# DLRM interactions and top MLP: 11 tables by one-hot products and 15 gathered, with one list of interleaved steps

### Which function is being tuned?

```python
e = jnp.stack([tbl_0[ids[:, 0]], ..., tbl_25[ids[:, 25]]], axis=1)      # 2048 x 26 x 128
all_vecs = jnp.concatenate([dense_proj[:, None, :], e], axis=1)         # 2048 x 27 x 128
interactions = jnp.einsum('bnd,bmd->bnm', all_vecs, all_vecs)
rows, cols = np.triu_indices(27, k=1)
z = jnp.concatenate([dense_proj, interactions[:, rows, cols]], axis=1)  # 479 columns
h = jnp.concatenate([z, r_dense_proj], axis=1)                          # 607 columns
h = jnp.maximum(h @ W_top1 + b_top1, 0.0)                               # 512
h = jnp.maximum(h @ W_top2 + b_top2, 0.0)                               # 256
y = h @ W_top3
```

### What was edited?

It is a new kernel for the same computation. Eleven tables are selected instead of nine: three steps of three tables with 1000 rows (eight chunks each) and one of two with 1250 rows (ten chunks). Fifteen are gathered, in four groups of four or three. All engines follow one unrolled list, PLAN, without a hardware loop; every selection is cut into two halves with other steps between. The selection steps use two pairs of banks in turn; there is one bank for transposes, emptied by ScalarE alone, and one for the towers, except in the last pair. The ids are compared as int32, three tables of 256 samples in one instruction, their runs 260 elements apart, in four one-hot slots. Products are stored and packed per tile instead of per pair, and the last tile has a tower of its own. The ids to be compared, the dense rows, the pair weights and the small columns reach the kernel already reordered, so the transposes and the trip of the ids through HBM that the kernel before has at its start are gone. The scratch for dynamic DMA descriptors is set to 4096.

```diff
-SELECTED = [4, 13, 14, 15, 17, 18, 19, 20, 21]
-CHUNKS = 8
-SELECTIONS = [[k for k in (q, q + 1) if k < NSEL] for q in range(0, NSEL, 2)]
+STEPS = [([4, 13, 14], 8), ([15, 17, 18], 8), ([19, 20, 21], 8), ([16, 26], 10)]
+SEL_P = 125
+NSEL = sum(len(fs) for fs, _ in STEPS)
+STEP_AT = [sum(len(fs) for fs, _ in STEPS[:q]) for q in range(len(STEPS))]
+WIDEST = max(len(fs) for fs, _ in STEPS)
+SPREAD_PITCH = COLS + 4
+SPREAD_SLOTS = 3
+HOT_SLOTS = 4
+PAIR_CHUNKS = sum(n for _, n in STEPS)
+CHUNK_AT = [sum(n for _, n in STEPS[:q]) for q in range(len(STEPS))]
-GROUPS = [(1, 1, 3), (5, 1, 4), (9, 1, 4), (22, 1, 4), (16, 10, 2)]
+GROUPS = [[1, 2, 3, 5], [6, 7, 8, 9], [10, 11, 12, 22], [23, 24, 25]]
+NGROUPS = len(GROUPS)
+NGATHER = sum(len(g) for g in GROUPS)
+SLOT_OF_GROUP = [sum(len(g) for g in GROUPS[:k]) for k in range(NGROUPS)]
+ORDER = [0] + [f for fs, _ in STEPS for f in fs] + [f for g in GROUPS for f in g]
+assert sorted(ORDER) == list(range(VECS))
+SEL_POS, GATHER_POS = 1, 1 + NSEL
-STEPS = ["select0", "group00", "select1", "group01", "select2", "group02", "split", "select3", "hidden1_0", "select4",
-         "group03", "group04", "hidden1_1", "products00", "group10", "hidden1_2", "group11", "products01", "group12",
-         "group13", "hidden1_3", "group14", "hidden2_0", "products10", "hidden2_1", "products11", "out"]
-MBANKS = 4
+UNITS = [(i, 0, COLS) for i in range(PAIRS - 1)] + [(PAIRS - 1, 0, P), (PAIRS - 1, P, COLS)]
+UNIT_USES = HC1 + HC2 + 1
+LAST_USES = (PAIRS - 1) * UNIT_USES
+DENSE_SLOTS = 3
+def plan():
+    out = [("select", 0, 0, 0), ("select", 0, 0, 1), ("select", 0, 1, 0), ("select", 0, 1, 1),
+           ("evict", 0, 0, 0), ("evict", 0, 1, 0), ("evict", 0, 0, 1), ("evict", 0, 1, 1)]
+    for i in range(PAIRS):
+        a, b, last = 2 * i, 2 * i + 1, i == PAIRS - 1
+        out += [("select", i, 2, 0), ("group", a, 0), ("select", i, 2, 1),
+                ("evict", i, 2, 0), ("evict", i, 2, 1)]
+        if i >= 2:
+            out += [("hidden2", i - 2, 0)]
+        out += [("select", i, 3, 0), ("group", a, 1)]
+        if i >= 2:
+            out += [("hidden2", i - 2, 1)]
+        out += [("select", i, 3, 1), ("evict", i, 3, 0), ("evict", i, 3, 1)]
+        out += [("group", a, 2)]
+        if i >= 2:
+            out += [("out", i - 2)]
+        out += [("group", a, 3)]
+        if i >= 1:
+            out += [("split", i - 1)]
+        out += [("products", a, 0), ("products", a, 1)]
+        if not last:
+            out += [("select", i + 1, 0, 0), ("group", b, 0)]
+            out += [("hidden1", i - 1, 0)] if i else []
+            out += [("select", i + 1, 0, 1), ("evict", i + 1, 0, 0)]
+            out += [("hidden1", i - 1, 1)] if i else []
+            out += [("group", b, 1), ("select", i + 1, 1, 0)]
+            out += [("hidden1", i - 1, 2)] if i else []
+            out += [("group", b, 2), ("select", i + 1, 1, 1), ("evict", i + 1, 1, 0),
+                    ("group", b, 3), ("products", b, 0), ("products", b, 1)]
+            out += [("hidden1", i - 1, 3)] if i else []
+            out += [("evict", i + 1, 0, 1), ("evict", i + 1, 1, 1)]
+        else:
+            out += [("group", b, 0)] + [("hidden1", i - 1, c) for c in range(HC1)] + [("group", b, 1)]
+            out += [("hidden2", i - 1, c) for c in range(HC2)] + [("out", i - 1), ("group", b, 2), ("split", i)]
+            out += [("hidden1", i, c) for c in range(HC1)] + [("hidden2", i, c) for c in range(HC2)] + [("out", i)]
+            out += [("group", b, 3), ("products", b, 0), ("products", b, 1), ("split", i + 1)]
+            out += [("hidden1", i + 1, c) for c in range(HC1)] + [("hidden2", i + 1, c) for c in range(HC2)]
+            out += [("out", i + 1)]
+    return out
+PLAN = plan()
+EVICTS = [step[1:] for step in PLAN if step[0] == "evict"]
...
-        ids_spread = sb("ids_spread", [P, 2, NSEL, P], f16)
-        onehot = sb("onehot", [P, CHUNKS, 2, COLS], f32r)
-        products_all = sb("products", [P, N_PER, 2, P])
-        bank_t = [bank(f"bank_t{k}") for k in range(2)]
-        bank_m = [bank(f"bank_m{k}") for k in range(MBANKS)]
+        spread = sb("spread", [P, SPREAD_SLOTS, WIDEST, SPREAD_PITCH], i32)
+        onehot = sb("onehot", [P, HOT_SLOTS, WIDEST * COLS], f32r)
+        products_all = sb("products", [P, N_PER, P])
+        bank_s = [bank(f"bank_s{k}") for k in range(4)]
+        bank_m = bank("bank_m")
+        bank_t = bank("bank_t")
+        def selected_bank(q, j):
+            return bank_s[2 * (q % 2) + j // 2], (j % 2) * COLS
+        def mlp_bank(use, width):
+            return (bank_m if use < LAST_USES else bank_s[use % 4])[:, 0:width]
+        def freed_by(use):
+            return use if use < LAST_USES else use - 3
...
+        @block.sync
+            def load_spread(u):
+                i, q = divmod(u, len(STEPS))
+                n = len(STEPS[q][0])
+                if u >= SPREAD_SLOTS:
+                    pi, pq = divmod(u - SPREAD_SLOTS, len(STEPS))
+                    sp.wait_ge(s_onehot, chunks_before(pi, pq) + STEPS[pq][1])
+                sp.dma_start(spread[:, u % SPREAD_SLOTS, 0:n, 0:COLS],
+                             ids_select[i:i + 1, STEP_AT[q]:STEP_AT[q] + n, :].to_broadcast([P, n, COLS])) \
+                    .then_inc(s_spread[u % SPREAD_SLOTS], 16)
+            def pack(t):
+                sp.wait_ge(s_g_act, 2 * t + 2)
+                sp.wait_ge(s_g_dve, 2 * t + 2)
+                if t >= 2 and t % 2 == 0:
+                    sp.wait_ge(s_packed_lo, t // 2)
+                for n in range(len(PLACED)):
+                    if t < TILES - 1 or n in LAST_BY_SP:
+                        pack_part(sp, t, n).then_inc(s_pack, 16)
...
+        @block.gpsimd
+            pool.wait_ge(s_ids, 16)
+            for t in range(TILES):
+                for g, features in enumerate(GROUPS):
+                    if t >= 2:
+                        pool.wait_ge(s_t, (t - 2) * NGROUPS + g + 1)
+                    for j, f in enumerate(features):
+                        pool.indirect_dma_start(
+                            out=gathered[:, t % 2, SLOT_OF_GROUP[g] + j, :], out_offset=None, in_=tables[f - 1][:, :],
+                            in_offset=bass.IndirectOffsetOnAxis(ap=ids_all[:, t, f - 1:f], axis=0)) \
+                            .then_inc(s_gath[t % 2][g], 16)
...
+        @block.tensor
+            def select(i, q, half):
+                features, chunks = STEPS[q]
+                if half == 0:
+                    if i > 0 or q >= 2:
+                        before = (i, q - 2) if q >= 2 else (i - 1, q + 2)
+                        pe.wait_ge(s_ev, evicted(*before, 1))
+                    if i == 0:
+                        pe.wait_ge(s_hi, STEP_AT[q] + len(features))
+                        pe.wait_ge(s_lo, STEP_AT[q] + len(features))
+                for c in range(half * chunks // 2, (half + 1) * chunks // 2):
+                    number = chunks_before(i, q) + c
+                    pe.wait_ge(s_onehot, number + 1)
+                    for j in range(len(features)):
+                        hi, lo, _, _ = table_of(STEP_AT[q] + j)
+                        dst, at = selected_bank(q, j)
+                        first_in_bank = at == 0
+                        for part in (hi, lo):
+                            last = nc.tensor.matmul(dst[:, at:at + COLS], part[0:SEL_P, c * D:(c + 1) * D],
+                                                    onehot[0:SEL_P, number % HOT_SLOTS, j * COLS:(j + 1) * COLS],
+                                                    start=part is hi and c == 0 and first_in_bank,
+                                                    stop=part is lo and c == chunks - 1, skip_group_check=True)
+                    last.then_inc(s_sel, 1)
+            def group(t, g):
+                u = t * NGROUPS + g
+                if u == 0:
+                    pe.wait_ge(s_ident, 1)
+                if u >= 1:
+                    pe.wait_ge(s_t_act, u)
+                n = len(GROUPS[g])
+                pe.wait_ge(s_gath[t % 2][g], 16 * n * (t // 2 + 1))
+                for j in range(n):
+                    last = nc.tensor.transpose(bank_t[:, j * P:(j + 1) * P],
+                                               gathered[:, t % 2, SLOT_OF_GROUP[g] + j, :], ident[:, :])
+                last.then_inc(s_t, 1)
+            def multiply(t, h):
+                i, s = divmod(t, 2)
+                if h == 0:
+                    pe.wait_ge(s_t_act, (t + 1) * NGROUPS)
+                    pe.wait_ge(s_ev, evicted(i, 3, s))
+                if t >= 1:
+                    pe.wait_ge(s_g_act, 2 * t + h - 1)
+                    pe.wait_ge(s_g_dve, 2 * t + h - 1)
+                for r in range(GRAM_ROWS):
+                    for j in range(4):
+                        b = s * P + h * 64 + j * GRAM_ROWS + r
+                        last = nc.tensor.matmul(bank_g[h][32 * j:32 * j + N_PER, r * N_PER:(r + 1) * N_PER],
```

(182 more changed lines are left out.)

657 lines of the change are left out of this document (151 added, 506 removed).

### What does the profiler show before the change?

One profiled execution on the slowest core, in us unless ns is written; L12 is line 12 of the kernel. 1 busy time (PEld: TensorE's weight loads), 2 busy tenths in 40 slices (PEclk: granted clock), 3 DMA queues, 4 the chain that ended last, 5 costly groups with the idle time before them and its releaser, 6 DMA issues.

```text
span 401.6 us, 14623 instructions
## 1 busy us (share of the span) xinstructions
PE 336.9 (84%) x6083; PEld 309.4 (77%) x6083; DVE 234.2 (58%) x477; ACT 162.2 (40%) x284; POOL 286.9 (71%) x287
## 2 busy tenths in 40 slices
PE   0189759993899985899899995999899999997697
PEld 0179649983799974899699874998689979996576
DVE  2599667852477562674767562873767566753210
ACT  2256434542334442254434442344334454444212
POOL 5887778777777777777777777777777777775120
PEclk9999958996799997799999998899999999998859
DMA  7799423232232314213232323213232313221110
GB/s 202 233 273 244 135 52 77 52 113 54 56 75 62 111 46 82 68 50 114 53 78 60 111 52 76 67 47 114 55 78 58 109 49 76 64 54 41 24 19 1
DMA packets 17428, 34.00 MB, mean 85 GB/s; under 512 B 6191, under 2 KB 10125, under 8 KB 17257
## 3 DMA queue, kind: packets, MB, share of 16 engines
q0 software_dynamic: 8960, 17.91, 17.2%
q1 hardware_dynamic: 7803, 12.86, 12.2%
q10 hardware_dynamic: 622, 2.59, 2.5%
HBM read 30.19 MB, written 0.05 MB: 75 GB/s over the span
## 4 chain that ended last, share of the span: by engine, by line
PE 48%; POOL 24%; issue 14%; DMA 6%; ACT 4%; DVE 2%; SPq 1%; DVEq 0%; POOLq 0%; ACTq 0%
POOL gathered L313 24%; PE bank_m L368 20%; PE bank_g L481 9%; PE bank_m L392 6%; PE bank_m L383 5%; PE bank_t L464 4%; DMA products<-in_tbl 3%; PE bank_m L376 2%; PE bank_m L399 1%; DMA ids_scratch<-packed 1%; ACT vecs L509 1%; DMA gathered<-in_tbl,ids_all 1%; PE bank_m L435 1%; DVE vecs L707 1%; PE bank_m L447 1%
## 5 line engine op out<-in xcount | busy, mean ns | idle before, releaser
L313 POOL DMA_INDIRECT gathered<-in_tbl,ids_all x272 | 281.4, 1035 | 84.9 <-issue 80.2
L368 PE MATMUL bank_m<-onehot,table_hi 125*128 125x256 f32 x576 | 149.3, 297 | 23.1 <-DVE onehot L691 14.2
L368 PE MATMUL bank_m<-onehot,table_lo 125*128 125x256 f32 x576 | 145.6, 290 | 1.0 <-issue 1.0
L691 DVE TENSOR_SCALAR onehot<-ids_spread,row_number 125x512 fp32r<-125x512 f16 (+1 forms) x320 | 132.9, 473 | 22.7 <-PE bank_m L368 16.9
L368 PEld LDWEIGHTS bank_m<-onehot,table_hi 125*128 125x128 f32 x576 | 115.1, 200 | 25.2 <-issue 25.0
L368 PEld LDWEIGHTS bank_m<-onehot,table_lo 125*128 125x128 f32 x576 | 115.3, 200 | 0.0
L509 ACT ACTIVATE vecs<-bank_m 128x256 f32<-128x256 f32 x72 | 44.6, 726 | 95.9 <-PE bank_m L368 95.9
L734 DVE COPY products<-bank_g 26x416 f32<-26x416 f32 x64 | 37.7, 588 | 63.9 <-PE bank_g L481 63.3
L481 PE MATMUL bank_g<-vecs 128*26 128x26 f32 x4096 | 56.0, 195 | 13.2 <-issue 9.5
L481 PEld LDWEIGHTS bank_g<-vecs 128*26 128x26 f32 x4096 | 46.1, 106 | 26.6 <-issue 21.5
L707 DVE COPY vecs<-bank_t 128x512 f32<-128x512 f32 (+2 forms) x40 | 41.5, 1038 | 35.3 <-PE bank_t L464 34.8
(11 more groups left out here) (43 smaller groups left out, 163.7 us busy)
## 6 DMA issues: line engine op xcount, KB each, us to landing
ids_spread<-ids_scratch SPq DMA_DIRECT2D x8, 576.0 KB
gathered<-in_tbl,ids_all POOLq DMA_INDIRECT x272
products<-in_tbl SPq DMA_DIRECT2D x6, 448.0 KB
products<-in_tbl ACTq DMA_DIRECT2D x3, 448.0 KB
vecs<-in_r_dense_proj ACTq DMA_DIRECT2D x1, 1024.0 KB, 12.0
packed<-products SPq DMA_DIRECT2D x7, 128.0 KB
packed<-products SPq DMA_DIRECT2D x7, 90.0 KB
w_sb<-in_W_top SPq DMA_DIRECT2D x1, 512.0 KB
```

The lines of the kernel that those rows point to most:

```text
L313: pool.indirect_dma_start(out=gathered[:, s, SLOT_OF_GROUP[g] + j, :], out_offset=None, in_=tables[f][:, :], in_offset=bass.IndirectOffset ...
L368: last = nc.tensor.matmul(bank_of(i, f"table{k}")[:, 0:COLS], part[0:SEL_P, k, c * D:(c + 1) * D], onehot[0:SEL_P, c, h, :], start=part is ...
L691: nc.vector.tensor_scalar(onehot[0:SEL_P, c, 0:n, :].rearrange("p k (s b) -> p k s b", s=2), ids_spread[0:SEL_P, :, k:k + n, :].rearrange( ...
```

### How fast was the old version?

| what | before |
|---|---|
| time, median of 3 runs | 402.47 us (400.93 to 403.58) |
| the profiled execution's own time | 403.42 us |
| its span | 401.6 us |
| mean granted clock of TensorE | 0.928 |
| TensorE (PE) busy | 336.9 us, 84% |
| VectorE (DVE) busy | 234.2 us, 58% |
| ScalarE (ACT) busy | 162.2 us, 40% |
| GpSimd (POOL) busy | 286.9 us, 71% |
| chain that ended last | PE 48%, POOL 24%, issue 14%, DMA 6%, ACT 4% |
| GB/s in the first four of 40 slices | 202, 233, 273, 244 |
| read from HBM | 30.19 MB |

### What was predicted before the run?

TensorE was to become the bound: 44 to 45 us per pair plus some 6 of waits, a period of 50. Start 48, pairs 40 and 46, five of 50, 24, then 45 gave 453 us, taken as 440, range 410 to 466.

### Faster or slower?

The kernel now needs 25.4% more time.

The kernel after the change takes 504.05 us (median of 4 runs, 502.10 to 505.12), the one before 401.70 us (400.11 to 403.58) beside it. The ratio is 1.254, 95% interval 1.247 to 1.261: slower by a quarter, about 102 us. 440 us was forecast, with a range of 410 to 466. The ratios leave disturbed executions out; where an experiment had some, its median still holds them.

The account below looks back on a forecast made before the run.

Parts of the forecast that it names:

- its last term: After half of the last pair: 45 us for the rest, in which the towers run almost alone.
- the five full pairs: Pairs after the two without a full tower: five periods of 50 us each.
- The period of a pair: Per pair: TensorE needs 44 to 45 us and becomes the bound; with some 6 us of waits, 50.
- 6 us of waits for stores: TensorE per pair: 2 to 3 us before each tile's grams, 1.7 us before the third selection; some 6 us.
- The clock was taken as full: TensorE's selection: 32 matmuls take 3.83 us at full clock, so selection goes from 17.3 to 22.1 us per pair.
- The start: Before the first pair's third selection: 11 tables loaded and split first, loads ending near 38 us, that selection starting near 48.
- the first two pairs: Pairs without a full tower, after the start: 40 and 46 us.
- The discount: On the whole sum: waits added serially, probably a little high, so 440 us was taken instead of 453.
- The other side: Whole kernel: waits hide, TensorE at full clock, 44 us per pair, selection by 20 us; ends near 395. Faster by over 1%: 0.12.
- The forecast's 0.6 to 0.9 us: VectorE's 768-wide one-hot writes: about 0.6 to 0.9 us against TensorE's 0.72 per chunk, costing little except in the first pair.

### Why the prediction had the direction right and the size wrong

The forecast was 440 us, slower because TensorE would become the bound; the kernel took 504.05 us for 401.70 before. The direction and the bound were right. What failed is the sum: its last term, 45 us from the first products of the last pair to the end, measured 65.4; the five full pairs were 13 us short; and 13 us were taken off without a ground.

**The main cause, shown.** The change moves the limit from GpSimd's gathers (34 per pair at about 1.27 us, 43 us) to one in-order stream of steps on TensorE that takes 52.5 us per pair, with waits for ScalarE in it, and that has more to do alone at both ends. GpSimd idles 104.1 us waiting for TensorE. The kernel before, its first small matmuls of the products and its last ones:

```profile
L481 PE MATMUL bank_g<-vecs x512: 184/222/243, 45.1 to 61.8; 128*26 128x26 f32 x171
...
379.14 0.30 PE bank_g L481 x5
```

and the kernel after:

```profile
72.14 2.30 PE bank_g L377 x137
...
476.64 0.77 PE bank_g L377 x38
```

Up to the first products the kernel after is 27 us later (72.1 for 45.1), from there to the last ones 71 us longer (405.3 for 334.3), and behind them 4 us (25.9 for 22.2); that is the whole difference of the two spans, 101.7 us.

Removing work shows that each part is on the path. With eight of ten chunks of the two added tables left out the kernel took 474.9 us, 29 less; with ScalarE storing a quarter of the samples 489.3 in the median and 484.2 at the least, 15 to 20 less; with one tower for the last pair instead of two of half width 491.1, 11 to 13 less; with six of eleven tables not loaded 498.1, 2 to 6 less. All four together took 429.6 us, ratio 1.074 to the kernel before, 72 to 75 less, and they add as stretches of one stream do. These are not shares of the 102 us: the kernel before also stores its vectors and loads nine tables. Only the added chunks and the second half tower are work that the change itself brought.

**The period of a pair was right to 5%.** The forecast said 44 to 45 us of TensorE work and 6 us of waits for stores, 50 in all. The trace has 43.4 us of work, 6.4 us of waits and 2.9 us of "issue" inside the products (two pieces, 1.08 and 1.80 us), 52.7 in one period and 52.5 on average. That the work agrees is in part luck: selection took 23.8 us where 22.1 were taken at full clock, and the other matmuls 19.6 where 22.9 were taken, from a window that held 607 of the small matmuls of the products instead of the 512 of a pair. The term that was missing is the 2.9 us. Sixteen such waits come to 20.9 us in the whole kernel; the kernel before had seven, 9.5 us, and its page showed them. What releases them no run here has shown.

**The clock was taken as full.** The mean granted clock was 0.886, and 0.928 in the kernel before. Groups of 24 selection matmuls that take 2.9 to 3.1 us at full clock took 5.21 us at 100 us (granted clock 0.50), 4.06 at 123, 4.34 at 279 and 4.53 at 385 us. Over pairs 1 to 6 such groups add some 8 us, by my estimate from the chain's rows; no run separates this.

**The start was too short by 7 us, the first two pairs by 10.** The forecast had the third selection at 48 us; it started at 54.9. The loads ended at 38.2 us as forecast, but VectorE compares only four chunks ahead of its last eight splits, and the next twelve chunks then took 0.93 us each, instead of TensorE's 0.72 at full clock. Two limits came out alike there: VectorE takes 0.93 us for a comparison, and TensorE, which had stood still for 17.7 us, ran the first 22 of 72 matmuls at a granted clock of 0.50, 0.213 us each. No run separates the two. The first pairs took 45.2 and 50.8 us where 40 and 46 were taken: the same unforecast pieces, in the second the 2.1 us that its first selection lost at half clock, and in the first 2.3 us in which VectorE prepares the dense and pair weights ahead of a comparison. Moving twelve comparisons forward, with the splits behind, started the third selection 6 us earlier but gave 502.3 us, no gain clear of the noise: the chain then waited for ids, which came in at 26.6 us while the tables were loading, and the third selection itself ran at a granted clock of 0.50 and took 5.49 us instead of 3.13.

**The end was too short by 20 us: this term was mis-sized most.** Behind the first products of the last pair the forecast had 45 us; it took 65.4. The forecast does not say how the 45 were made up. The tower of the pair before took 13 us there (440.7 to 453.9): it ran on one bank, each step waiting for ScalarE's 0.48 us. Two towers of half width followed. With one tower of full width instead, the kernel was 11 to 13 us faster, so one half tower cost nearly what a whole one does; the other 7 to 9 us of the miss stay open.

Two things make a half tower as dear as a whole one here. The first layer costs the same at the same clock: nine matmuls of 128 columns took 1.81 us at a granted clock of 0.50, nine of 256 columns 1.92 us, and 1.08 at 1.00. And the half towers stayed at 0.50, while the whole tower of the kernel with one last tower began at 0.50 and was at 1.00 four microseconds later. The second layer, in plain float32, does take half the time for half the columns at one clock (0.22 us each for 128 columns, 0.47 for 256 in the kernel before, both at 0.50), but at 1.00 the 256 columns took 0.23. The Trainium skill, in "TensorE: Matmul & The Clock Gate", section "What's actually happening", says that half rate is the default and activity lifts it. The trace agrees as to the two levels; but TensorE was busy for 9.65 of the 9.70 us from 456.9 to 466.6 us, and for 8.87 of 8.90 from 486.6 on, and the clock stayed at 0.50 all the while. What kept it there no run shows.

**The discount was not founded.** The forecast's own sum was 453 us, and 13 us were taken off because waits added up serially were "probably a little high". The waits came out 0.4 us per pair higher. The 503.3 us of the trace divide, like the forecast, into 54.9 us up to the first pair's third selection, then 45.2, 50.8, five times 52.5, 24.3 for half of the last pair (24 forecast) and 65.4; against the terms of the 453 (48, 40, 46, 250, 24 and 45) the misses are 7, 5, 5, 13, none and 20. The range was set around the discounted number, and all misses went one way because each term counted work and the foreseen waits, but none for half clock and none for the waits of "issue".

**The other side did not come.** The forecast's other case, that the waits hide behind the interleaved steps and selection starts by 20 us, gave 395 us. TensorE did start its first four chunks at 19.8 us, but then waited until 42 us, and 6.4 us of waits stayed in each pair.

### What carries over to other kernels?

Taking work from the engine that sets the pace pays only up to the slack of the next one: here GpSimd had to lose 5 us per pair, and TensorE, 2 us behind, got 4 us more plus 6 us of waits. When one engine follows a list of steps, look at each step's last store before it and what that engine does in between; a wait of 1 to 2 us, three or four times per period, is as dear as the added matmuls. Before a batch is cut in half to shorten the end, measure whether half the columns take half the time, and at which granted clock the halves run, and add up a forecast as it stands instead of discounting it.

### What did the runs show of the hardware?

- Fp32r is the type of the operands of the selection and of most of the first layer. Such matmuls of 128 and of 256 columns cost nearly the same at half clock: 0.201 us each (1.81 us for nine) and 0.213 us (1.92 for nine). At full clock only 256 columns were seen, 0.12 us each. Plain float32 matmuls did halve: at half clock 0.218 us each for 128 columns (3.49 us for 16) and 0.466 for 256 (3.73 us for eight, in the kernel before).
- In the first layer of a half tower TensorE worked for 9.65 of 9.70 us (456.9 to 466.6 us) without its granted clock rising from 0.50.
- A comparison of 768 int32 elements costs VectorE twice one of 512, not one and a half times. The groups by shape of the kernel after, 240 to 300 us (busy, mean ns):

```profile
L577 DVE TENSOR_SCALAR onehot<-spread,row 125x768 fp32r<-125x768 int32 x32 | 30.3, 1005 | 9.0 <-PE bank_s L347 8.9
...
L577 DVE TENSOR_SCALAR onehot<-spread,row 125x512 fp32r<-125x512 int32 x10 | 4.8, 488 | 4.3 <-PE bank_s L347 2.4 <-issue 1.9
```

  In busy time that is 0.95 us for three runs of 256 and 0.48 us for two, and 0.44 us for 512 elements of f16 in the kernel before. The Trainium skill, in "VectorE: DVE Perf Modes", section "What auto-detection actually checks", states that the mode of two elements per cycle through two ports wants the outermost dimensions of source and destination both even, or equal. In the program both are three runs of 256, so equal, and the rule as it reads would give the faster mode; the slow time fits it only if the destination, which is contiguous, counts as one run of 768. No run varied the number of runs at one length. The forecast's 0.6 to 0.9 us just missed it; in the steady pairs VectorE still waited for TensorE.
- Within the products TensorE stopped 0.8 to 2.0 us for "issue" sixteen times in the unrolled kernel, once per tile, and seven times in the kernel before, whose middle pairs are a loop. The cause is not shown.
- Loads issued among big ones come late: ids issued at 4.4 us landed at 26.6 us in the kernel with VectorE's start reordered, while the tables were loading. With six of eleven tables not loaded the slowest of the first six loads of ids took 14.0 us to land, for 26.8 in the kernel after.
